# Spectral norms from unnormalised v: v W as a row of wide f32 pieces, squared and summed on ScalarE

**Trace summary.** The page is one execution under the profiler, slowest core; times in us unless marked ns, Lnnn a source line. Parts: engine busy times, 40 slices in busy tenths (PEclk is TensorE's granted clock), DMA queues, the critical chain, the costliest instruction groups (busy, mean ns, idle before and its releaser), DMA issues.

```text
span 399.0 us, 7494 instructions; the slowest of 8 cores (397.1 to 399.0 us)
## 1 busy us (share of the span) xinstructions
PE 369.4 (93%) x2778; PEld 300.1 (75%) x2778; DVE 269.2 (67%) x659; ACT 223.3 (56%) x391; POOL 152.0 (38%) x219
## 2 busy tenths in 40 slices
PE   0569899999999999999999999999999999999996
PEld 0357777765464555554479999999999999999996
DVE  2366756798988989927336787586956769475443
ACT  1747545257767777768866763635345463553331
POOL 6547034054523553462157492031332314323231
PEclk9989999779999999999999999999999999999999
DMA  7856648369812002012036000000000000000000
GB/s 164 200 183 197 226 139 180 71 161 230 164 40 81 1 3 81 2 51 110 0 95 240 0 2 2 0 2 2 1 2 2 0 2 1 2 2 26 2 2 26
DMA packets 14203, 26.89 MB, mean 67 GB/s; under 512 B 3293, under 2 KB 7752, under 8 KB 13768
## 3 DMA queue, kind: packets, MB, share of 16 engines
q1 hardware_dynamic: 13558, 26.24, 23.9%
q10 hardware_dynamic: 610, 0.18, 0.3%
HBM read 19.01 MB, written 5.78 MB: 62 GB/s over the span
## 4 chain that ended last, share of the span: by engine, by line
PE 71%; DVE 13%; ACT 6%; DMA 4%; issue 3%; SPq 1%; POOL 0%; ACTq 0%; DVEq 0%
PE ps L957 8%; PE ps L958 8%; PE ps L959 8%; PE bank L1076 8%; PE bank L1119 6%; PE bank L957 5%; PE ps L1096 5%; PE bank L959 5%; PE bank L958 5%; DMA xs<-xk_in 4%; PE ps L1099 4%; DVE part L1417 3%; PE bank L1122 2%; DVE hf L1663 1%; ACT pr L863 1%
## 5 line engine op out<-in xcount | busy, mean ns | idle before, releaser
L957 PE MATMUL ps<-xtf,whi 128*128 128x256 f32 x320 | 91.2, 285 | 1.4 <-DVE hf L1663 1.4
L958 PE MATMUL ps<-xtf,whi 128*128 128x256 f32 x320 | 90.5, 283 | 0.0
L959 PE MATMUL ps<-xtf,w_lo 128*128 128x256 f32 x320 | 90.5, 283 | 0.0
L737 POOL TENSOR_TENSOR hh<-hf,hh 128x512 fp32r<-128x512 f32 x30 | 39.4, 1313 | 105.7 <-ACT hh L933 105.7
L1076 PE MATMUL bank<-kp,qp 97*128 97x512 f32 x144 | 59.9, 450 | 3.2 <-DVE part L1417 1.8
L957 PEld LDWEIGHTS ps<-xtf,whi 128*128 128x128 f32 x320 | 61.2, 191 | 2.1 <-POOL w_lo L637 1.0
L933 ACT ACTIVATE hh<-hf 128x512 fp32r<-128x512 f32 x40 | 25.3, 632 | 66.7 <-DVE hf L1663 66.6
L958 PEld LDWEIGHTS ps<-xtf,whi 128*128 128x128 f32 x320 | 61.2, 191 | 0.0
L959 PEld LDWEIGHTS ps<-xtf,w_lo 128*128 128x128 f32 x320 | 61.2, 191 | 0.0
L1417 DVE TENSOR_REDUCE part<-bank 128x1 f32<-128x512 f32 x84 | 53.4, 684 | 6.7 <-PE bank L1076 6.5
L1663 DVE SCALAR_TENSOR_TENSOR hf<-ps,b,sil 128x256 f32<-128x256 f32 x80 | 34.9, 478 | 33.7 <-PE ps L959 20.6
(11 more groups left out here) (222 smaller groups left out, 696.8 us busy)
## 6 DMA issues: line engine op xcount, KB each, us to landing
w_raw<-wffn_in SPq DMA_DIRECT2D x10, 768.0 KB, 8.4
k_split<-kst SPq DMA_DIRECT2D x8, 512.0 KB, 3.6
kp<-k_split SPq DMA_DIRECT2D x6, 512.0 KB, 15.1
xs<-xk_in SPq DMA_DIRECT2D x4, 512.0 KB, 13.9
qp<-q_split SPq DMA_DIRECT2D x24, 64.0 KB, 3.9
kp<-kst SPq DMA_DIRECT2D x24, 64.0 KB, 2.1
kp<-k_split SPq DMA_DIRECT2D x3, 384.0 KB, 7.3
q_split<-kst SPq DMA_DIRECT2D x2, 512.0 KB, 3.2
```

Source lines behind the costliest of these rows:

```text
L737: pool.tensor_tensor(hh[u % HRING][1][:, :, :], hf[u % 2][:, :, :], hh[u % HRING][0][:, :, :].bitcast(f32), ALU.subtract).then_inc(s_hlo, 1)
L957: pe.matmul(out_ap, lh, rh, start=start, stop=False)
L958: pe.matmul(out_ap, lh, rl, start=False, stop=False)
L959: return pe.matmul(out_ap, ll, rh, start=False, stop=stop)
```

**Starting point.**

| what | value |
|---|---|
| median of three runs | 401.81 us (401.77 to 402.06) |
| profiled execution | 400.7 us, span 399.0 us on the slowest core |
| PE busy | 369.4 us, 93% |
| DVE busy | 269.2 us, 67% |
| ACT busy | 223.3 us, 56% |
| POOL busy | 152.0 us, 38% |
| chain that ended last | PE 71%, DVE 13%, ACT 6%, DMA 4% |

**Reference program.**

```python
def sn_dense(x, W, u, sigma_param):
    v = W @ u
    v = v / norm(v)
    u2 = W.T @ v
    u2 = u2 / norm(u2)
    sigma = einsum('c,cd,d->', v, W, u2)     # equals norm(W.T @ v)
    return x @ (sigma_param[0] / sigma * W)

qkv = sn_dense(layernorm(x), W_qkv, u_qkv, sigma_qkv)      # W_qkv 256 x 768
att = softmax(causal(q @ k.T * hd ** -0.5)) @ v            # 16 heads of 16
x = x + sn_dense(att, W_proj, u_proj, sigma_proj)          # W_proj 256 x 256
x = x + moe(layernorm(x)); x = x + gated(layernorm(x)); x = x + moe(layernorm(x))
```

**Change tried.** v is no longer normalised. The squares of both W u and (W u) W are summed, and the scale is (|v W|^2)^-0.5 (|v|^2)^0.5. The product v W has v as its weights (one column), W as the moving operand, and gives a row on one partition, in pieces of 512 and 256 columns of f32. ScalarE squares and sums the row and v; two small matmuls spread each pair of sums over the partitions; GpSimd computes the powers and products. `BACK_AT` and `SUM_AT` say after which items of the stream TensorE's parts come.

```diff
-NBACK = 3 * KC + KC
-SIG0 = MAX0 - sum(EARLY[NSEQ - 1]) + 1
-SIG_BACK = {SIG0 + 11 + i: i for i in range(NBACK)}
-BACK_DONE = max(SIG_BACK)
-SIG_PE = {SIG0 + 3: "norms", BACK_DONE + 3: "sigmas"}
-SIG_DVE = {SIG0: "squares", SIG0 + 5: "norms", SIG0 + 8: "scaled", BACK_DONE + 1: "back", BACK_DONE + 5: "sigmas",
-           BACK_DONE + 8: "scales"}
+BACK = [(0, k, cols) for k in range(KC) for cols in ((0, CH), (CH, 3 * D))] + [(1, g, (0, D)) for g in range(NG)]
+BACK_AT = dict(zip((15, 16, 17, 18, 28, 29, 30, 31), range(len(BACK))))
+SUM_AT = {21: 0, 36: 1}
+SCALE_AT = 30
...
-        sig_ps = [tr[:, i, :] for i in range(2)]
+        sig_ps = tr[:, :, :].rearrange("p r c -> p (r c)")
+        sig_row = [sig_ps[0:1, 0:3 * D], sig_ps[0:1, 3 * D:4 * D]]
...
-            pool.wait_ge(s_sig, 1)
+            pool.memset(pexp[:, 0:1], 0.5).then_inc(s_pexp, 1)
+            pool.memset(pexp[:, 1:2], -0.5).then_inc(s_pexp, 1)
+            pool.wait_ge(s_vr, 1)
             empty_queries(1)
-            pool.wait_ge(s_sig, 4)
-            pool.tensor_tensor(rn[:, :], nrm[:, :], mhalf[:, 0:2], ALU.pow).then_inc(s_sig, 1)
             empty_queries(2)
-            pool.wait_ge(s_sig, 12)
-            pool.tensor_tensor(rs[:, :], sg[:, :], mhalf[:, 0:2], ALU.pow).then_inc(s_sig, 1)
+            def scale(i):
+                pool.wait_ge(s_sg, i + 1)
+                pool.tensor_tensor(pw[:, 2 * i:2 * i + 2], sg[:, 2 * i:2 * i + 2], pexp[:, :], ALU.pow).then_inc(s_pw, 1)
+                pool.wait_ge(s_pw, 2 * i + 1)
+                pool.tensor_tensor(rs[:, i:i + 1], pw[:, 2 * i:2 * i + 1], pw[:, 2 * i + 1:2 * i + 2], ALU.mult).then_inc(s_pw, 1)
+                pool.wait_ge(s_pw, 2 * i + 2)
+                pool.tensor_tensor(scl[:, i:i + 1], rs[:, i:i + 1], sp_in[:, i:i + 1], ALU.mult).then_inc(s_scl, 1)
+            pool.wait_ge(s_sigma, 2 * 16)
+            pool.wait_ge(s_pexp, 2)
+            scale(0)
...
-            pool.wait_ge(s_sig, 15)
-            pool.tensor_scalar(wph[:, :, :], wp_raw[:, :, :], scl2[:, 1:2], None, ALU.mult).then_inc(s_wph, 1)
+            scale(1)
+            pool.wait_ge(s_scl, 2)
+            pool.tensor_tensor(scl2[:, :], scl[:, 0:1], scl[:, 1:2], ALU.mult).then_inc(s_scl, 1)
+            pool.wait_ge(s_scl, 3)
+            pool.tensor_scalar(wph[:, :, :], wp_raw[:, :, :], scl2[:, 0:1], None, ALU.mult).then_inc(s_wph, 1)
...
+            def sum_squares(i):
+                act.wait_ge(s_back, i + 1)
+                if i == 0:
+                    act.wait_ge(s_vr, 1)
+                parts_ = slice(0, KC) if i == 0 else slice(KC, KC + NG)
+                act.activation(vsq[:, parts_], vr[:, parts_], ACT.Square, accum_out=vs[:, i:i + 1])
+                act.activation(sig_row[i], sig_row[i], ACT.Square, accum_out=us[:, i:i + 1]).then_inc(s_us, 1)
+            def sums_copy(i):
+                act.wait_ge(s_sum, i + 1)
+                act.activation(sg[:, 2 * i:2 * i + 2], sig_ps[:, 2 * i:2 * i + 2], ACT.Copy).then_inc(s_sg, 1)
...
+            sum_squares(0)
             for i in range(len(PAIRS)):
                 difference_above(i)
+                if i == 2:
+                    sums_copy(0)
                 if i in (2, 5):
                     values_out(KCH - 1, i // 3)
...
+            sum_squares(1)
             transposed_max(STREAM.index((0, "turn")))
-            act.wait_ge(s_sig, 16)
+            sums_copy(1)
+            act.wait_ge(s_scale, 1)
...
-            def norms():
-                pe.wait_ge(s_sig, 2)
-                pe.wait_ge(s_xlo, NSEQ)
-                for n, (k0, k1) in enumerate(((0, KC), (KC, KC + NG))):
-                    for k in range(k0, k1):
-                        mm = pe.matmul(sig_ps[0][:, n:n + 1], ones[:, :], vsq[:, k:k + 1], start=(k == k0), stop=(k == k1 - 1))
-                mm.then_inc(s_sig, 1)
-            def back_product(m):
-                if m == 0:
-                    pe.wait_ge(s_sig, 6)
-                w, first, parts, ms = (wq, 0, KC, m) if m < 3 * KC else (wp_raw, KC, NG, m - 3 * KC)
-                for k in range(parts):
-                    mm = pe.matmul(sig_ps[1][:, m:m + 1], w[:, k, ms * P:(ms + 1) * P], vn[:, first + k:first + k + 1],
-                                   start=(k == 0), stop=(k == parts - 1))
-                if m == NBACK - 1:
-                    mm.then_inc(s_sig, 1)
-            def sigmas():
-                pe.wait_ge(s_sig, 10)
-                pe.matmul(sig_ps[0][:, 8:10], ones[:, :], u2s[:, 0:2], start=True, stop=True).then_inc(s_sig, 1)
+            def back_piece(i):
+                w, k, (c0, c1) = BACK[i]
+                last = k == (NG if w else KC) - 1
+                if i == 0:
+                    pe.wait_ge(s_vr, 1)
+                    pe.wait_ge(s_xlo, NSEQ)
+                part_ = vr[:, KC + k:KC + k + 1] if w else vr[:, k:k + 1]
+                mm = pe.matmul(sig_row[w][:, c0:c1], part_, (wp_raw if w else wq)[:, k, c0:c1], start=(k == 0), stop=last)
+                if last and c1 == (D if w else 3 * D):
+                    mm.then_inc(s_back, 1)
+            def norm_sums(i):
+                pe.wait_ge(s_us, i + 1)
+                pe.matmul(sig_ps[:, 2 * i:2 * i + 1], ones[:, :], vs[:, i:i + 1], start=True, stop=True)
+                pe.matmul(sig_ps[:, 2 * i + 1:2 * i + 2], ones[0:1, :], us[:, i:i + 1], start=True, stop=True).then_inc(s_sum, 1)
...
-            pe.wait_ge(s_sig, 12)
+            pe.wait_ge(s_sg, 2)
...
-            def sig_start():
...
-            def sig_norms():
...
-            def sig_scaled():
...
-            def sig_squares():
...
-            def sig_sigmas():
...
-            def sig_scales():
...
+            def exp_scale_of():
+                dve.wait_ge(s_scl, 1)
+                dve.tensor_scalar(exp_scale[:, :], scl[:, 0:1], scl[:, 0:1], HD ** -0.5, ALU.mult, ALU.mult).then_inc(s_scale, 1)
```

More of the change, by code:

```diff
@@ L272, in build @@
         vsq = sb("vsq", [P, KC + NG])
[L273 to L279, removed]
+        vs = sb("vs", [P, 2])
+        us = sb("us", [1, 2])
+        sg = sb("sg", [P, 4])
+        pexp = sb("pexp", [P, 2])
+        pw = sb("pw", [P, 4])
         rs = sb("rs", [P, 2])
@@ L282, in build @@
         scl = sb("scl", [P, 2])
-        scl2 = sb("scl2", [P, 2])
+        scl2 = sb("scl2", [P, 1])
         exp_scale = sb("exp_scale", [P, 1])
@@ L416, in build @@
         s_qzero = sem("s_qzero")
-        s_sig, s_prod, s_whi, s_wlo, s_wlo_v, s_wph, s_wpl = (
-            sem(n) for n in ("s_sig", "s_prod", "s_whi", "s_wlo", "s_wlo_v", "s_wph", "s_wpl"))
+        s_vr, s_back, s_us, s_sum, s_sg, s_pw, s_scl, s_scale = (
+            sem(n) for n in ("s_vr", "s_back", "s_us", "s_sum", "s_sg", "s_pw", "s_scl", "s_scale"))
+        s_pexp = sem("s_pexp")
+        s_prod, s_whi, s_wlo, s_wlo_v, s_wph, s_wpl = (
+            sem(n) for n in ("s_prod", "s_whi", "s_wlo", "s_wlo_v", "s_wph", "s_wpl"))
         s_stats, s_aggr, s_var, s_rstd, s_shift, s_xn, s_xna = (
@@ L782, in sig_sums @@
                     i = act.activation(cols, cols, ACT.Copy, accum_out=vr[:, KC + k:KC + k + 1])
-                i.then_inc(s_sig, 1)
+                i.then_inc(s_vr, 1)
+            def sum_squares(i):
[8 more added lines that the diff above has]
+                act.activation(sg[:, 2 * i:2 * i + 2], sig_ps[:, 2 * i:2 * i + 2], ACT.Copy).then_inc(s_sg, 1)
             def projection_high(n):
@@ L1136, in project_out @@
                     mm.then_inc(s_pj, 1)
-            sig_steps = {"norms": norms, "sigmas": sigmas}
             def max_and_norm(i):
                 max_item(i)
[L1142 to L1145, removed]
+                if i in BACK_AT:
+                    back_piece(BACK_AT[i])
+                if i in SUM_AT:
+                    norm_sums(SUM_AT[i])
             pe.wait_ge(s_const, 5)
@@ L1344, in keys_low @@
                 dve.tensor_tensor(kst[i % KST][:, 1, :], pk[m], kst[i % KST][:, 0, :].bitcast(f32), ALU.subtract).then_inc(s_klo, 1)
-            def sig_start():
-                dve.wait_ge(s_sig, 1)
-                dve.tensor_tensor(vsq[:, :], vr[:, :], vr[:, :], ALU.mult).then_inc(s_sig, 1)
-            def sig_norms():
-                dve.wait_ge(s_sig, 3)
-                dve.tensor_copy(nrm[:, :], sig_ps[0][:, 0:2]).then_inc(s_sig, 1)
-            def sig_scaled():
-                dve.wait_ge(s_sig, 5)
-                dve.tensor_scalar(vn[:, 0:KC], vr[:, 0:KC], rn[:, 0:1], None, ALU.mult)
-                dve.tensor_scalar(vn[:, KC:KC + NG], vr[:, KC:KC + NG], rn[:, 1:2], None, ALU.mult).then_inc(s_sig, 1)
-            def sig_squares():
[L1361 to L1367, removed]
-            def sig_sigmas():
-                dve.wait_ge(s_sig, 11)
-                dve.tensor_copy(sg[:, :], sig_ps[0][:, 8:10]).then_inc(s_sig, 1)
-            def sig_scales():
[L1374 to L1381, removed]
+            def exp_scale_of():
+                dve.wait_ge(s_scl, 1)
```

(9 more changed lines are left out.)

**Predicted.** TensorE and VectorE alternate before the first scores and TensorE leads attention; -2.8 - 1.2 - 1.2 + 2.6 + 0.5 = -2.1 us, taken as -1.7 after weighing the clock: 400.1 us, range 397.8 to 402.3.

**Effect.** The kernel needs nearly the same time, 0.42% less.

The kernel went from 401.94 us (median of six, 401.77 to 403.56) to 400.31 us (median of six, 400.08 to 401.65). The ratio is 0.9958, 95% interval 0.9942 to 0.9973: 1.6 us less, faster by 0.4%. The forecast was 400.1 us.

A forecast was written before the change was run, and what follows sets the result against it.

The forecast's parts named there:

- The short matmuls among the pairs and behind them: End of prologue, behind items 22 to 29: removing one-column products saves 2.8 us of 4.3, as VectorE caps part.
- the sums: Two new sums on TensorE cost about 0.5 us each, one of them hidden: +0.5 us.
- The small VectorE operations: Behind items 30 to 37: copies, squares, sums and scales move to ScalarE and GpSimd, saving about 1.2 us more.
- The wide row of W_qkv: Behind items 15 to 18: 1,536 columns of wide f32 pieces cost TensorE 2.6 us.
- the old norm sums: Early part of the stretch: TensorE loses 12 short records, saving 1.2 us.
- The wide pieces of W_proj: Behind items 28 to 31: 1.7 us of wide f32 pieces, mostly hidden under VectorE's maxima.
- The clock in the attention: Low clock from 76 to 86 us: staying put loses 0.5 to 1 us; avoided by denser columns, about 1 us won.
- The strongest way to the other side: Low clock moves wholly into attention, where half-speed TensorE work costs 3 to 4 us, giving 403.3 us; 0.11 for slower overall.

**Why the prediction was right, and which of its terms were off.**

The change made the kernel 1.6 us faster (401.94 to 400.31 us, ratio 0.9958 with the interval 0.9942 to 0.9973), and 400.1 us was forecast. The main cause is that twenty one-column matmuls left the stretch in which the score maxima are found, where TensorE set the pace: from the first pair of key blocks to the first scores the mean core took 19.34 us before and 17.05 us after, 2.3 us less. The short matmuls, with the low clock that came early beside them, had held that stretch up by 2.4 us and small VectorE operations by 0.4; new sums placed in it took 0.5 back. Wide f32 pieces ahead of that stretch, and a clock that is low in the first attention steps, took part of it back.

That the forecast lies 0.2 us from the result is in part luck. Three of its terms were off by 0.6, 0.8 and 1.0 us, a fourth by 0.3, and their errors cancelled; the engines, the signs and the stretch were right.

- **The short matmuls among the pairs and behind them.** 2.8 us was forecast for all groups, from 0.45 us of TensorE's time for each group of four records and a cut for what VectorE would cap. The cut rested on 0.84 us for a maximum, which adds two records that overlap; the period of 1.14 us less the 0.39 idle gives 0.75. With the products put back on top of the changed kernel, five groups cost 1.50 us up to the last pair, and that closes this stage: -1.50 for the groups, +0.52 for the sums placed there, -0.99 measured. Up to the transposition of the maxima the stage behind it fell by 1.12 us, of which 0.38 is VectorE's small operations; the other 0.74 is TensorE's: VectorE had waited 0.38 to 0.89 us there for a block behind the last groups, and waits no more. The term was 2.2 us, not 2.8.
- **The small VectorE operations.** 1.2 us was forecast for them. The four ahead of the last maximum of the first group held the next maximum up by 0.54 us, the one that is left by 0.13, and between the two maxima 0.38 us was saved. The rest cost nothing: with twelve small operations put back, the stages grew by 0.86 us (the kernel by 0.7), of which 0.69 came from four in that one place; those ahead of the pairs cost nothing, as VectorE waited there for the first Relu, and those behind hardly anything. The term was 0.4 us: it was mis-sized by counting what the operations take and not what they hold up.
- **The wide row of W_qkv.** The forecast was 2.6 us, less 1.2 us for the old norm sums: +1.4. On the three cores whose clock was undisturbed before, the time from v to the first pair went from 11.04 to 12.39 us: +1.35. The pieces take 2.94 us of the chain, and cutting them to 32 columns, which take 0.60, gave back the whole difference of 2.34 us. The wide pieces of W_proj, forecast to hide mostly, cost nothing: VectorE does not wait for the items behind which they stand.
- **A stretch of low clock that was overlooked.** On the other five cores the kernel before ran 3.4 us at 1.2 GHz just ahead of the pairs, and needed 12.57 us for the same stage. After the change it is gone, so the mean core lost only 0.39 us instead of 1.35. It was in the rows of those cores, and the forecast had read the slowest core alone. That this stretch came from the old norm sums is not shown: no run put them back.
- **The clock in the attention.** The forecast charged 0.5 to 1 us if the low stretch stayed, and credited 1 us if it went; it took 0.4 us. Neither came: it begins 3 to 5 us later and is much shorter (3.4 or 6.8 us, not 10.2 or 13.7). The part that was cut off lay in the prologue, and was not free there: before the change VectorE's wait behind the last short matmuls was 0.38 us on the core where the clock fell latest (12.7 us after the first pair) and 0.89 us where it fell earliest (12.0), and from the transposition to the first scores 4.00 us at the low clock became 3.70 us where the clock now stays up. In the attention, 4.1 us of low clock became 4.6 us, and scores to end grew by 0.28 us. With the 0.17 us won ahead of the scores, the clock cost 0.1 us, not 0.4. What it still costs is 1.5 us: with one matmul more, whose result is not used, behind each of the last nine items the clock never fell there, and scores to end came to 315.51 us instead of 317.01.
- **The strongest way to the other side** was a low clock wholly inside the attention, at 3 to 4 us. Where it lies came nearly true: of 5.1 us on the mean core 4.6 are in the attention. Its price did not: 4.1 us lay there before, and all of it costs 1.5 us.

The stages with their measured sizes: +0.39, -0.99, -1.12, -0.17, +0.28, together -1.6 us; and as the forecast's terms: short matmuls -2.2, small operations -0.4, the row and the old norms +0.4, the sums +0.5, the clock +0.1. How the 0.74 us between the last pair and the transposition divides between fewer short matmuls and fewer of them at low clock is not settled by a run. The smallest wait over the cores, 0.38 us where the clock fell latest, against 0.60 on the mean core, puts some 0.2 us on the clock, as an estimate. When the short ones were put back beside the wide ones, the clock fell while TensorE still set the pace, and the stretch grew by 6.8 us.

The Trainium skill, "TensorE: Matmul & The Clock Gate", section "What's actually happening", says that the granted clock has two levels and follows how busy the array has recently been. The two levels are what the rows show. That TensorE's records fill a stretch does not tell the two cases apart: they took 2.00 of 2.00 us between 74 and 76 us both with the short products put back, where the clock fell at 77 us on the core read, and in the changed kernel, where it fell at 80 us.

**What to carry to other kernels.**

What a short matmul takes of its engine is the most that its removal can give: each group took TensorE 0.45 us, and 0.04 to 0.44 us of it arrived, 0.30 on average, as ScalarE's Relu or its copy of the values led once the group was gone. Small operations cost what they take only in the stretch where their engine leads; the same operations were free 13 us earlier. Read the clock of every core, not of the slowest alone. Before a low clock is written off because another engine leads at that point, look where it ends: filling TensorE's waits with matmuls that nothing reads cost 0.24 us and gave 1.5 us back in the stage behind, and the kernel went from 400.31 to 399.08 us.

**What was not expected of the hardware.**

- One-column products bring the low clock forward. With them the granted clock fell to 0.50 some 12.0 to 12.7 us (before) and 12.4 to 14.5 us (put back) after the first pair; without them after 15.8 to 17.6 us, though in the 2 us ahead of the fall TensorE's records left no gap with them in (2.00 of 2.00 us).
- The low stretches around the pairs and the first attention steps came in few lengths over all cores of these runs: 3.4, 6.8, 10.2 and 13.7 us, and 17.1 us on five cores with the short products put back.
- In the low stretch TensorE's f32 and f32r matmuls slowed alike, the 256-column f32 piece from 0.52 to 0.94 us and an item from 0.43 to 0.73 us, and with both kinds of product in, the 2.0 to 2.6 us expected became 6.8 us.
